# Two buffers for the rounded context of a decoder kernel, and an earlier place for the work that fills them

## The diff under test

The rounded context gets a second buffer: `cq_even` for even batches and `cq_odd` for odd ones. GpSimd does its four subtractions for the next batch in its steps 46 to 49, one in each, and waits ahead of the first for the product `vTk` of step 28, in place of the last V product of step 49.

```diff
-        cq_s, x1qT_s = view(0, DC, SEQ, dt=BF16), view(0, DC, SEQ, dt=BF16)
+        cq_even, x1qT_s = view(0, DC, SEQ, dt=BF16), view(0, DC, SEQ, dt=BF16)
         EARLY = used[0]
         x1q_s = view(0, TT, DIM, dt=FP8)
+        cq_odd = view(0, DC, SEQ, dt=BF16)
...
+        def rounded_context(batch):
+
+            return cq_odd if batch % 2 else cq_even
...
-                    last = mm(B6, wK[:, k, p * P:(p + 1) * P], cq_s[:, k, :], start=k == 0, stop=k == DC - 1)
+                    last = mm(B6, wK[:, k, p * P:(p + 1) * P], rounded_context(r.i + (p < 2))[:, k, :], start=k == 0, stop=k == DC - 1)
...
-                        last = mm(B7[:, t * P:(t + 1) * P], cq_s[:, k, t * P:(t + 1) * P], wV[:, k, p * P:(p + 1) * P],
+                        last = mm(B7[:, t * P:(t + 1) * P], rounded_context(r.i + (p < 1))[:, k, t * P:(t + 1) * P], wV[:, k, p * P:(p + 1) * P],
...
                     if r.own:
-                        po.wait_ge(p7, r.number("V", PAIRS - 1) + 1)
-                signal(G.tensor_tensor(quarter(cq_s, n), quarter(cT_s, n), quarter(qm_s, n), ALU.subtract), n, g_cq)
+                        po.wait_ge(p7, r.number("vTk") + 1)
+                signal(G.tensor_tensor(quarter(rounded_context(r.i + 1), n), quarter(cT_s, n), quarter(qm_s, n), ALU.subtract), n, g_cq)
...
-                    if r.ahead and u in (52, 53):
-                        context_subtract(r, 2 * u - 104)
-                        context_subtract(r, 2 * u - 103)
+                    if r.ahead and u in range(46, 50):
+                        context_subtract(r, u - 46)
```

## What the kernel has to compute

```python
def _L0_xattn_ref(query_input, key_input, value_input, W_Q, W_K, W_V, W_O, b_Q, b_K, b_V, b_O):
    q = jnp.einsum('bpm,hmd->bphd', fp8_round(query_input), fp8_round(W_Q)) + b_Q
    k = jnp.einsum('bpm,hmd->bphd', fp8_round(key_input), fp8_round(W_K)) + b_K
    v = jnp.einsum('bpm,hmd->bphd', fp8_round(value_input), fp8_round(W_V)) + b_V
    scores = jnp.einsum('bqhd,bkhd->bhqk', q, k) / attn_scale
    scores = jnp.where(causal[None, None], scores, jnp.float32(IGNORE))
    pattern = jax.nn.softmax(scores, axis=-1)
    z = jnp.einsum('bkhd,bhqk->bqhd', v, pattern)
    return jnp.einsum('bqhd,hdm->bqm', z, W_O) + b_O

x = _layernorm(x + _L0_attn_ref(x, ...))
x = _layernorm(x + _L0_xattn_ref(x, ctx_1024, ctx_1024, ...))
x = _layernorm(x + _L0_ffn_ref(x, ...))
```

## Where the time went without the edit

| | |
|---|---|
| median of 3 runs | 1476.55 us (1472.25 to 1477.11) |
| the profiled execution, its time | 1475.09 us |
| its span | 1473.3 us |
| TensorE busy | 1291.2 us (88%) |
| VectorE busy | 1011.0 us (69%) |
| ScalarE busy | 708.5 us (48%) |
| GpSimd busy | 603.9 us (41%) |
| TensorE's wait at L529 for L1404 | 6.1 us in 7 waits |
| GpSimd's wait at L1404 for L543 | 20.1 us in 7 waits |

### One profiled run, no edit

The page is one execution under the profiler, slowest core; times in us unless marked ns, Lnnn a source line. Parts: engine busy times, 40 slices in busy tenths (PEclk is TensorE's granted clock), DMA queues, the critical chain, the costliest instruction groups (busy, mean ns, idle before and its releaser), DMA issues.

```text
span 1473.3 us, 27200 instructions
## 1 busy us (share of the span) xinstructions
PE 1291.2 (88%) x8124; PEld 928.1 (63%) x8200; DVE 1011.0 (69%) x3262; ACT 708.5 (48%) x1866; POOL 603.9 (41%) x858
## 2 busy tenths in 40 slices
PE   4389899899899899989989989885799999999990
PEld 3256576576576566566567656563588888888870
DVE  5768767767767767767867875769555555555556
ACT  1166646657646656666665664755222222222220
POOL 2135424524524523442542542422444444444434
PEclk9589999999999999999999999997799999999995
DMA  4300000001001001000000000056266666777657
GB/s 154 108 1 15 30 16 29 30 1 44 30 1 44 4 28 33 13 30 30 16 30 30 15 2 30 1 215 187 78 151 150 148 150 148 149 148 150 149 106 232
DMA packets 79947, 107.67 MB, mean 73 GB/s; under 512 B 12896, under 2 KB 49248, under 8 KB 79680
## 3 DMA queue, kind: packets, MB, share of 16 engines
q1 hardware_dynamic: 66176, 87.25, 20.9%
q0 software_dynamic: 13632, 18.69, 7.5%
HBM read 83.87 MB, written 22.05 MB: 72 GB/s over the span
## 4 chain that ended last, share of the span: by engine, by line
PE 67%; DVE 16%; ACT 8%; issue 6%; DMA 2%; SPq 1%; POOL 0%; DVEq 0%; POOLq 0%; ACTq 0%
PE PS L731 13%; PE PS L642 10%; PE PS L753 9%; PE PS L626 7%; PE PS L553 6%; PE PS L616 5%; ACT arena L823 4%; DVE arena L1048 3%; PE PS L488 3%; PE PS L543 2%; ACT w2H L799 2%; PE PS L745 2%; PE PS L514 2%; PE PS L480 2%; DVE w1H L1057 1%
## 5 line engine op out<-in xcount | busy, mean ns | idle before, releaser
L1426 POOL TENSOR_SCALAR arena<-arena 128x512 f32<-128x512 f32 (+3 forms) x512 | 276.5, 544 | 416.6 <-DVE arena L1053 413.2
L823 ACT ACTIVATE arena<-arena 128x512 f32<-128x512 f32 (+3 forms) x512 | 285.4, 558 | 158.3 <-DVE arena L1048 153.9
L1048 DVE CUSTOM_DVE_ANT_0 arena<-PS,cst 128x512 f32<-128x512 f32 (+3 forms) x512 | 244.0, 477 | 10.4 <-PE PS L616 10.2
L626 PE MATMUL PS<-cst,arena 128*128 128x128 f32 x1280 | 225.2, 289 | 19.0 <-ACT arena L842 10.4
L626 PEld LDWEIGHTS PS<-cst,arena 128*128 128x128 f32 x1280 | 142.5, 143 | 101.4 <-issue 47.4
L616 PE MATMUL PS<-w2H 64*128 64x512 f32 (+3 forms) x1536 | 190.6, 354 | 12.5 <-DVE arena L1048 12.1
L1463 POOL DMA_INDIRECT sum_rows<-arena,scatter_l x71 | 112.5, 1585 | 182.8 <-DVE arena L1324 160.8
L929 ACT ACTIVATE hT<-PS 128x512 f32<-128x512 f32 x71 | 42.5, 599 | 275.9 <-PE PS L745 275.9
L616 PEld LDWEIGHTS PS<-w2H 64*128 64x128 f32 x1536 | 116.2, 188 | 77.3 <-DVE arena L1048 48.5
L842 ACT ACTIVATE arena<-PS 128x512 f32<-128x512 f32 (+3 forms) x256 | 110.3, 431 | 113.0 <-PE PS L626 113.0
L642 PE MATMUL PS<-arena 128*64 128x512 f32 (+3 forms) x1024 | 155.4, 444 | 8.9 <-DVE w2H L963 8.1
(11 more groups left out here) (167 smaller groups left out, 2243.3 us busy)
## 6 DMA issues: line engine op xcount, KB each, us to landing
arena<-in_b SPq DMA_DIRECT2D x142, 256.0 KB, 4.4
arena<-in_xT SPq DMA_DIRECT2D x8, 512.0 KB, 3.8
arena<-in_cT SPq DMA_DIRECT2D x8, 512.0 KB, 4.8
arena<-in_x SPq DMA_DIRECT2D x8, 512.0 KB, 3.9
x_rows<-arena SPq DMA_DIRECT2D x8, 512.0 KB, 3.7
sum_rows<-arena SPq DMA_DIRECT2D x8, 512.0 KB, 4.1
arena<-in_W1T SPq DMA_DIRECT2D x1, 4096.0 KB, 24.1
arena<-in_W3T SPq DMA_DIRECT2D x1, 4096.0 KB, 16.6
```

What stands on the lines that cost most here:

```text
L626: last = nc.tensor.transpose(PS[:, 4 + e, j * P:(j + 1) * P], prob[:, u % BUFS, j * P:(j + 1) * P], ident)
L823: A(prob[:, b, 0:n], prob[:, b, 0:n], ACT.Exp, bias=smin[:, b:b + 1], scale=-1.0, accum_out=ssum[:, b:b + 1]).then_inc(a_e, 1)
L1048: V.tensor_tensor_reduce(prob[:, b, 0:n], PS[:, score_bank(r, u), 0:n], cst[:, C_MASK + SEQ - n:C_MASK + SEQ], 1.0, 3.0 * FAR, ALU.add, AL ...
L1426: G.tensor_scalar(prob[:, b, 0:n], prob[:, b, 0:n], sinv[:, b:b + 1], 1.0, ALU.mult, ALU.mult).then_inc(g_n, 1)
```

## Expected

The prediction took steps 46 to 56 as a loop through all engines, none full. A gain of 0 to 0.1 us a round and nothing added summed to 0 to -1 us; it forecast 1475.9 us, range 1472.0 to 1478.5 us.

## Measured

New time over old: 1.0065, so slower.

| | before | after |
|---|---|---|
| median | 1475.07 us (6 runs, 1471.96 to 1477.11) | 1484.51 us (6 runs, 1482.93 to 1486.13) |
| the profiled execution, its time | 1475.09 us | 1484.43 us |
| its span | 1473.3 us | 1482.6 us |

The ratio of after to before is 1.0065, 95% interval 1.005 to 1.0081: slower by 9.4 us. The forecast was 1475.9 us, no change to speak of, with 1478.5 us as its upper end.

A forecast was written before the change was run, and what follows sets the result against it.

The forecast's parts named there:

- Seven waits of 0.87 us ahead of K 0 go, and come back as a wait for ScalarE ahead of Q 0: TensorE, next batch's first products: at most 6.1 us of waiting removed, only 0 to 0.1 us a round gained.
- strongest other way: TensorE's later steps move up with K 0: seven rounds give 6.1 us, time 1470.4 us; chance of faster 0.16.
- Four subtractions of 0.71 us fit between the normalizations, with 0.5 us of slack at step 49, and add nothing: GpSimd, steps 46 to 49: step 49's normalization ends at 851.8, TensorE's transposes start at 852.36, so nothing is added.
- the sum: GpSimd's step 49 normalization ends at 847.42 + 2.27 + 3 x 0.71 = 851.8; whole change 0 to -1 us.

## Review

### Why the prediction was wrong

The attention part takes one batch per round, and rounds 0 to 6 also prepare the next batch. K 0 and Q 0 are the next batch's first K and Q products on TensorE. x1 is the layer's input to the cross attention, which VectorE converts to FP8.

- **The main cause.** The kernel took 1484.5 us in place of 1475.1 because the change put four GpSimd subtractions of 0.73 us beside the four VectorE conversions of x1 to FP8, which read and write SBUF. A conversion takes 395 to 406 ns when GpSimd is idle, and up to 785 ns beside GpSimd's subtractions and normalizations. The four of a round grew from 1.80 to 2.58 us. They stand ahead of the row minimum that TensorE's next scores wait for, so TensorE's idle time there grew from 0.86 to 1.31 us, and its clock then fell to 1.2 GHz for a stretch in seven of seven rounds, in three of seven before. With four such subtractions, whose result nobody reads, added to the kernel before, it took 1487.6 us against 1474.9.
- **The account.** Rounds 0 to 6 became 9.9 us longer, and 9.3 of these are in rounds 1 to 6, from 690.9 to 700.2 us. Six rounds of the kernel before at full clock would take 6 x 114.83 = 689.0 us. The changed kernel with TensorE's gap filled by needless matmuls, whose clock did not fall, took 693.5 us for them. So the longer conversions cost 693.5 - 689.0 = 4.5 us. The low clock cost 700.2 - 693.5 = 6.7 us after and 690.9 - 689.0 = 1.9 us before, which is 4.8 us more. The split takes it that the filling adds nothing to a round by itself; no run shows that alone. The 0.6 us of round 0 are not split, as its first microseconds run at the low clock in every kernel, for 7 to 10 us.
- **"Seven waits of 0.87 us ahead of K 0 go, and come back as a wait for ScalarE ahead of Q 0": right.** The wait went, and TensorE's wait ahead of Q 0 grew from 0.41 to 1.22 us. With the two buffers and the subtractions in their old place, the kernel took 1474.6 us against 1474.9, and undisturbed rounds kept their 114.8 us. The prediction's strongest other way, that these waits were on the path, is refuted by the same run.
- **"Four subtractions of 0.71 us fit between the normalizations, with 0.5 us of slack at step 49, and add nothing": the step that failed.** GpSimd's own queue was reckoned well enough. The normalization of step 49 ended 4.54 us after that of step 46 began (854.66 to 859.20); the sum gives 4.4. Lateness is not what cost: with powers of 3 columns, 0.86 us long, added to the kernel before in the same four steps, it took 1472.5 us. What the sum lacked was the other engine. It took each duration as fixed whatever ran beside it, and put the price on VectorE at nothing without a reason; it was 0.78 us of conversions a round. The trace of before had the evidence: in a round's first pair, the conversion that met a normalization took 593 ns and the next, with GpSimd idle, 395. And the conversions ahead of the first round, beside GpSimd's subtractions, took 699 to 809.
- **A port that VectorE and GpSimd share.** The Trainium skill, "SBUF — State Buffer", section "Who interferes with whom", says that a VectorE `tensor_scalar` in a two-port mode and a GpSimd instruction exclude each other: whichever is issued first holds a shared pair of SBUF ports for the whole instruction. The traces agree in part. These conversions are `tensor_scalar` from SBUF to SBUF and grow to as much as 785 ns. The row minimum beside them, which reads PSUM, stays at 0.53 us. They do not agree on "the whole instruction": the powers, 0.86 us long on 3 columns, did not slow the conversions that ran inside them (403 and 406 ns), and in the kernel before, a conversion that began some 0.2 us before the recorded end of a normalization took 406 ns. So here what counts is the access to memory, not how long GpSimd is busy. No run shows the port itself; that part is the page's.
- **The clock was not in the sum at all.** The prediction named no gap ahead of the scores of step 54, computed in step 48. In the kernel before, TensorE sat idle there for 0.86 us a round, and the clock fell behind it in three rounds of seven; the two of these among rounds 1 to 6 lost 1.9 us together. With 1.1 us of useless matmuls in that place, no round lost the clock there, and the changed kernel took 1477.4 us instead of 1484.5. The Trainium skill, "TensorE: Matmul & The Clock Gate", section "A second HAM failure mode: psum-queue depth-cycling", tells of a kernel whose clock alternates through short idle times between groups of matmuls. The rounds here agree, with gaps of 0.86 and 1.31 us.

### What to carry to other kernels

Before moving work into an idle stretch of GpSimd, list what VectorE runs there: here conversions of 256 columns from SBUF to SBUF, 0.40 us each, lengthened by up to 0.39 us, and the row minimum, which reads PSUM, did not. Look in the trace for one operation with two durations, and ask what ran beside the long one; the median hides it. Where the granted clock already falls in some rounds, treat the gap ahead of the fall as critical: here 0.45 us more of it went with a fall in seven rounds of seven in place of three, and rounds with a fall were 0.6 to 2.2 us longer than with the gap filled.

### What the runs showed of the hardware that was not expected

- Filling TensorE's idle time with 16 needless matmuls a round made the changed kernel 7.1 us faster (1477.4 against 1484.5): the granted clock then stayed at 1.00 behind that place in all seven rounds.
- Four extra powers on GpSimd made the kernel before faster, 1472.5 us against 1474.9 (ratio 0.9981, 0.9968 to 0.9994). With them the normalizations met the conversions less, whose four of a round went from 1.80 to 1.64 us, TensorE's gap went from 0.86 to 0.68 us, and no round lost the clock behind it. Rounds 1 to 6 took 688.1 us in place of 690.9. Which part each of these has is not separated.
- The loss goes both ways: a GpSimd normalization of 512 columns that ran beside conversions took 0.80 us (858.40), against 0.69 us between the powers, when no conversion ran (845.38).
